# Mixture stage: four low halves of late expert weights made by GpSimd

## The diff under test

GpSimd makes the low halves of the late pieces 7, 10, 13 and 15 (second matrix of expert 4, second of expert 5, first and second of expert 6, the last half of the columns each). It takes two instructions for one: the raw half is scaled in place, then the high half is subtracted. Pieces 7 and 10 come ahead of the product of the gate weights in GpSimd's queue, 13 and 15 behind it. VectorE makes the other thirteen, two in each expert where it had three or two. TensorE's products wait for GpSimd's pieces on a semaphore of their own. The gate weights are turned at experts 4 and 5, where it was 1 and 2.

```diff
@@ -91,6 +91,7 @@
     PER = 2 * CHUNKS
     LATE = ([(e, 0, half) for e in (READY, READY + 1) for half in range(2)] + [(e, 1, half) for e in (READY, READY + 1) for half in range(2)]
             + [(e, which, half) for e in range(READY + 2, E) for which in range(2) for half in range(2)])
+    POOLED = (7, 10, 13, 15)
 
     def __init__(self, a, raw, slots, arena, sem):
         self.a = a
@@ -111,12 +112,21 @@
         self.late_loaded = [sem(f"w_late_loaded{i}") for i in range(2)]
         self.hi_done, self.lo_done = sem("w_hi_done"), sem("w_lo_done")
         self.late_hi, self.late_lo = sem("w_late_hi"), sem("w_late_lo")
+        self.pool_lo, self.pool_scaled = sem("w_pool_lo"), sem("w_pool_scaled")
 
     def low_done(self, e, chunks):
 
         if e >= READY:
-            return self.late_lo, self.LATE.index((e, chunks // self.CHUNKS - 1, 1)) + 1
+            n = self.LATE.index((e, chunks // self.CHUNKS - 1, 1)) + 1
+            return self.late_lo, n - sum(i < n for i in self.POOLED)
         return self.lo_done, self.PER * e + chunks
+
+    def wait_pool(self, pe, e, which):
+
+        last = self.LATE.index((e, which, 1)) if e >= READY else 0
+        n = sum(i <= last for i in self.POOLED)
+        if any(i in self.POOLED for i in (last - 1, last)):
+            pe.wait_ge(self.pool_lo, n)
 
     def part(self, e, which, n, c0, width):
 
@@ -178,6 +188,18 @@
         dve.wait_ge(self.late_hi, i + 1)
         dve.scalar_tensor_tensor(self.part(e, which, 1, c0, HALF), self.raw[e, which][:, c0:c0 + HALF], EXPERT_SCALE[which],
                                  self.part(e, which, 0, c0, HALF), ALU.mult, ALU.subtract).then_inc(self.late_lo, 1)
+
+
+    def pool_low(self, pool, n):
+
+        i = self.POOLED[n]
+        e, which, half = self.LATE[i]
+        c0 = half * HALF
+        pool.wait_ge(self.late_hi, i + 1)
+        raw = self.raw[e, which][:, c0:c0 + HALF]
+        pool.tensor_scalar(raw, raw, EXPERT_SCALE[which], None, ALU.mult).then_inc(self.pool_scaled, 1)
+        pool.wait_ge(self.pool_scaled, n + 1)
+        pool.tensor_tensor(self.part(e, which, 1, c0, HALF), raw, self.part(e, which, 0, c0, HALF), ALU.subtract).then_inc(self.pool_lo, 1)
 
 
 class Ranking:
@@ -2393,11 +2415,14 @@
         stored = sem("c_stored")
         block = stack.enter_context(nc.Block())
 
+        POOLED_FIRST = 2
+        WEIGHTS_AT = 4
         HIGH_START = 4
         LOW_START = 3
         HIGH_EARLY = 2
         HIGH_PER = (3, 3, 2, 2, 2, 2, 0, 0)
-        LOW_PER = (3, 3, 3, 2, 2, 2, 2, 0)
+        LOW_PER = (2, 2, 2, 2, 2, 2, 1, 0)
+        LOW_ORDER = [i for i in range(len(expert_w.LATE)) if i not in expert_w.POOLED]
 
         def slots_of(buf, b):
 
@@ -2444,7 +2469,10 @@
         def _(pool):
 
             pool.memset(gw_one[:, :, :, :], 0.0).then_inc(gw_done, 1)
-            settle(pool, passed, (probs_step, 3), (gw_done, 1))
+            settle(pool, passed, (gw_done, 1))
+            for n in range(POOLED_FIRST):
+                expert_w.pool_low(pool, n)
+            settle(pool, passed, (probs_step, 3), (expert_w.pool_lo, POOLED_FIRST))
             pool.tensor_tensor(gw.rearrange("p b (e c) -> p (b e) c", c=CAP), gather.rearrange("p b (e c) -> p (b e) c", c=CAP),
                                probs.rearrange("p b e -> p (b e)").unsqueeze(2).to_broadcast([T, B * E, CAP]),
                                ALU.mult).then_inc(gw_done, 1)
@@ -2452,6 +2480,10 @@
             for i in range(SINGLE):
                 e = FULL + i
                 pool.tensor_copy(gw_one[:, i, 0:B * B:B + 1, :], gw[:, :, e * CAP:(e + 1) * CAP]).then_inc(gw_done, 1)
+            settle(pool, passed, (gw_done, 2 + SINGLE))
+            for n in range(POOLED_FIRST, len(expert_w.POOLED)):
+                expert_w.pool_low(pool, n)
+            settle(pool, passed, (expert_w.pool_lo, len(expert_w.POOLED)))
             for pair in range(B // 2):
                 rows = slice(2 * pair, 2 * pair + 2)
                 settle(pool, passed, (mom_done, pair + 1))
@@ -2482,6 +2514,7 @@
                     pe.matmul(ps[:, 0:GW], bias[:, :], pick[:, ef:ef + GF].unsqueeze(2).to_broadcast([P, GF, ES]), start=True, stop=False)
                     if g == 0:
                         pe.wait_ge(*expert_w.low_done(e, expert_w.CHUNKS))
+                        expert_w.wait_pool(pe, e, 0)
                     for i in range(GF):
                         for k in range(KD):
                             c0 = k * FF + (g * GF + i) * P
@@ -2492,6 +2525,7 @@
             def second(e):
 
                 pe.wait_ge(*expert_w.low_done(e, expert_w.PER))
+                expert_w.wait_pool(pe, e, 1)
                 pe.wait_ge(h_lo_done, first_use(e, GROUPS - 1) + 1)
                 for k in range(KD):
                     at_least(pe, y_taken[k], e)
@@ -2568,8 +2602,8 @@
             for e in range(E):
                 if e + 1 < E:
                     first(e + 1)
-                if 1 <= e <= SINGLE + 1:
-                    turn_weights(e - 1)
+                if WEIGHTS_AT <= e <= WEIGHTS_AT + SINGLE:
+                    turn_weights(e - WEIGHTS_AT)
                 if e == FULL:
                     turn_full()
                 second(e)
@@ -2624,8 +2658,8 @@
                         expert_w.late_high(act, i)
                 if e >= 1:
                     rows(e - 1)
-                if 2 <= e <= SINGLE + 2:
-                    turned_weights(e - 2)
+                if WEIGHTS_AT < e <= WEIGHTS_AT + SINGLE + 1:
+                    turned_weights(e - WEIGHTS_AT - 1)
             act.wait_ge(y_turned, 1)
             act.activation(y_n[:, 0:2, :], half_ps[0][0:FSLOTS, :].rearrange("p (b d) -> p b d", b=2), ACT.Identity).then_inc(y_n_done[0], 1)
             rows(E - 1)
@@ -2679,7 +2713,7 @@
                     if (e, g) == (0, 0):
                         probabilities()
                     for i in chunks_of(LOW_PER, LOW_START, e, g):
-                        expert_w.late_low(dve, i)
+                        expert_w.late_low(dve, LOW_ORDER[i])
                 if e >= 1:
                     rows(e - 1)
             dve.wait_ge(y_turned, 2)
```

## What the kernel has to compute

```python
probs = softmax(x @ Wr + br); topk_p, topk_e = top_k(probs, 2)
cap = int(T / E * 1.25)                      # 17 slots an expert and batch
buf = x scattered to its slots               # (E, B * cap, C); tokens over capacity dropped
h = relu(einsum('enc,ech->enh', buf, W1) + b1)
y = einsum('enh,ehc->enc', h, W2) + b2
y_tok = y[slot of each token and choice] * p
x = layernorm(x + y_tok.sum over the two choices)
```

## The kernel as it stood

| what | value |
|---|---|
| median of 3 runs | 357.83 us (357.34 to 358.65) |
| profiled execution | 357.81 us |
| span of its slowest core (core 5) | 356.0 us; the eight cores 345.5 to 356.0 |
| busy over the span: TensorE, VectorE, ScalarE, GpSimd | 86%, 70%, 60%, 31% |
| VectorE busy, 320 to 330 and 330 to 340 us | 10.00 of 10 us in both |
| TensorE busy, 320 to 330 and 330 to 340 us | 7.29 and 10.00 of 10 us |
| GpSimd busy, 320 to 340 us | 0 |

### One profiled run, no edit

How to read it: one execution, slowest core, us unless ns; L and a number is a source line. 1 busy time by engine, 2 the same in 40 slices (tenths; PEclk the granted TensorE clock), 3 DMA queues, 4 the chain that set the end, 5 groups by cost and what they waited for, 6 DMA issues and landing times. The chain is left out here.

```text
span 356.0 us, 8300 instructions; the slowest of 8 cores (345.5 to 356.0 us)
## 1 busy us (share of the span) xinstructions
PE 305.5 (86%) x3130; PEld 228.4 (64%) x3130; DVE 248.7 (70%) x640; ACT 214.2 (60%) x465; POOL 110.1 (31%) x196
## 2 busy tenths in 40 slices
PE   0949898998979999869969899999989979876992
PEld 0934356887976478535646676667656857666991
DVE  0645760846536984877668897888788895789954
ACT  1366895635126641358568786788577883597730
POOL 0150001552146401103265546554243641140002
PEclk9978999999689999999969999999999996999998
DMA  6963123020030000410510304021030723299101
GB/s 162 298 171 130 16 103 120 12 109 3 0 120 0 3 0 2 133 77 2 186 58 0 120 3 121 1 79 44 0 121 0 283 75 120 49 323 312 34 4 52
DMA packets 19935, 30.62 MB, mean 86 GB/s; under 512 B 1748, under 2 KB 16068, under 8 KB 19896
## 3 DMA queue, kind: packets, MB, share of 16 engines
q1 hardware_dynamic: 19896, 30.10, 26.6%
HBM read 29.64 MB, written 0.46 MB: 85 GB/s over the span
## 5 line engine op out<-in xcount | busy, mean ns | idle before, releaser
L2285 POOL TENSOR_SCALAR arena<-arena,p_rec 112x375 f32<-112x375 f32 x64 | 45.7, 714 | 80.3 <-DVE p_rec L2088 80.3
L2064 DVE CUSTOM_DVE_ANT_0 arena<-b_s,arena 112x375 f32<-112x375 f32 x64 | 34.5, 541 | 12.8 <-PE b_s L1674 9.8
L1684 PE MATMUL pair<-ident,arena 112*125 112x112 f32 x192 | 35.4, 297 | 7.1 <-POOL arena L2285 6.3
L1684 PEld LDWEIGHTS pair<-ident,arena 112*125 112x125 f32 x192 | 28.2, 196 | 18.5 <-POOL arena L2285 8.3
L1906 ACT ACTIVATE arena<-arena,neg_max 112x375 f32<-112x375 f32 x64 | 38.8, 607 | 0.4 <-DVE neg_max L2064 0.4
L1913 ACT ACTIVATE arena<-pair 125x336 f16<-125x336 f32 x64 | 28.6, 447 | 17.4 <-PE pair L1684 17.2
L79 PE MATMUL b_pb<-arena 128*128 128x375 f16 (+2 forms) x100 | 35.4, 354 | 1.9 <-DVE arena L2033 1.2
L81 PE MATMUL b_pb<-arena 128*128 128x375 f16 (+2 forms) x100 | 35.2, 352 | 0.0
L80 PE MATMUL b_pb<-arena 128*128 128x375 f16 (+2 forms) x100 | 35.1, 351 | 0.0
L2093 DVE TENSOR_TENSOR arena<-pair,arena 125x336 f16<-125x336 f32 x64 | 31.7, 497 | 2.5 <-ACT arena L1913 2.1
L1205 POOL TENSOR_SCALAR_AFFINE_SELECT sm<-sm 112x448 f32<-112x448 f32 x16 | 9.4, 602 | 46.6 <-ACT sm L884 46.4
(11 more groups left out here) (363 smaller groups left out, 983.0 us busy)
## 6 DMA issues: line engine op xcount, KB each, us to landing
w_raw<-in_L_ffn_W_dram SPq DMA_DIRECT2D x10, 1024.0 KB, 6.1
arena<-in_L_ffn_W_dram SPq DMA_DIRECT2D x6, 1024.0 KB, 7.2
head_stage<-in_L_xattn_Wkv_dram SPq DMA_DIRECT2D x2, 1024.0 KB, 10.3
ff<-in_L_attn_w_dram SPq DMA_DIRECT2D x2, 1024.0 KB, 5.4
arena<-in_ctx_dram SPq DMA_DIRECT2D x4, 375.0 KB
a_turned<-in_wq_turned_dram SPq DMA_DIRECT2D x2, 512.0 KB, 7.1
a_turned<-in_wk_turned_dram SPq DMA_DIRECT2D x2, 512.0 KB, 9.6
ff<-in_L_attn_wv_dram SPq DMA_DIRECT2D x1, 1024.0 KB, 11.1
```

What stands on the lines that cost most here:

```text
L1684: mm = pe.transpose(t_ps[h % 2][0:JP, t * T:(t + 1) * T], p32[:, h % 4, t * JP:(t + 1) * JP], ident[0:T, 0:T])
L2064: dve.tensor_tensor_reduce(s_neg[:, h % 4, :], s_ps[h % 2][0:T, 0:S2], mask_bias[:, par, :], -1.0, 3.4e38, ALU.add, ALU.min, neg_max[:, h ...
L2285: pool.tensor_scalar(p32[:, h % 4, :], p32[:, h % 4, :], p_rec[:, h % 4:h % 4 + 1], 0.0, ALU.mult, ALU.add).then_inc(p_norm_done, 1)
```

## A guess before measuring

VectorE was taken to set the mixture stage's pace, taking turns with GpSimd: 2.3 us lost per pooled half, 9 for four, 6 staying after about a third off, plus the turn's under 1; predicted 363.5 us, range 357.0 to 368.5.

## On the chip

The kernel now needs 0.71% more time.

The changed kernel takes 359.76 us (median of 20 runs), the kernel before 357.34 us in the same runs. The ratio is 1.0071, with a 95% interval of 1.0042 to 1.0101: slower by about 2.5 us.

What follows compares the result with a forecast made beforehand.

Steps and rivals of the forecast that it cites:

- VectorE's queue bounds the stage: Mixture stage: VectorE sets the pace; TensorE waits 2.7 us in two waits for output rows queued behind three low halves.
- the two engines take turns: Mixture stage: an instruction of GpSimd and a low half of VectorE exclude each other, read from rows of the profile before.
- 3.5 us lost on VectorE's queue for each pooled half: Per low half moved: GpSimd's 4.3 us less two 0.4 us gaps; 1.2 come back, 2.3 lost, 9 us for four.
- The scaling was put at 1.9 us: GpSimd's first instruction per low half: 1.9 us for 1,024 columns, by the per-column time of 714 ns for 375.
- The subtraction was put at 2.4 us: GpSimd's second instruction per low half: 2.4 us for 1,024 columns, by the per-column time of 876 ns for 375.
- a third of the loss would fall where VectorE waits anyway, or be bought back by the thinner order: Mixture stage: about a third of the 9 us falls in VectorE's waits for TensorE or is regained by thinner low halves.
- the late turn costs under 1 us: Turning the gate weights later leaves a TensorE wait for a stretch without one, costing under 1 us.
- The strongest way to the other side: If the engines overlap freely, TensorE's 2.7 us of waits and some smaller ones go, less the turn: 355.5 us.

## Looking back

### Why the prediction was right in its direction and wrong in its size

**The main cause.** GpSimd's scalings and subtractions hold VectorE's low halves up, so VectorE's queue, which sets the pace of the mixture stage, became no shorter by giving away four low halves. On cores without a fall of the clock or a pause of TensorE in the stage, the fourteen low halves left in it (one of them ahead of the first expert) take 23.7 us where eighteen took 22.3, and the stage takes 42.0 us where it took 39.0. With GpSimd's eight instructions left out and all else as changed, the same fourteen take 17.5 us and the stage's median over the cores falls from 42.0 to 38.7 us (39.3 before the change). With the eight instructions put beside a VectorE that makes all its low halves as before, into tiles that nobody reads, the eighteen take 31.4 us and the stage 47.9. The change made the kernel slower by 0.7% (ratio 1.0071, interval 1.0042 to 1.0101), about 2.5 us; the forecast, 363.5 us, was 5.7 over the kernel before.

**That VectorE's queue bounds the stage: held.** Before the change TensorE waited 2.7 us in two waits for output rows that stood behind low halves. After it, the same wait is 5.7 us in three on a core without such marks. The stage is 42.0 us on all eight cores, also where TensorE's clock fell, which is how a stage looks that TensorE does not set.

**That the two engines take turns: held for the subtractions, and for the scalings only in part.** It was read from two places of the trace before. The trace after shows it with each subtraction but the last, behind which no low half came: low halves of 2.69, 2.61 and 2.61 us beside 1.21 alone. Beside the scalings low halves were held up too, but less than a turn would take (below). VectorE's instructions with one operand in PSUM are not held up (0.42 to 0.44 us with and without GpSimd). The Trainium skill, "SBUF — State Buffer", section "Who interferes with whom", has the rule: an instruction of VectorE with two SBUF inputs and one of GpSimd that reads SBUF contend for a shared port, and the second to issue blocks. For the subtractions the trace agrees, with the numbers just given.

**The step that failed: 3.5 us lost on VectorE's queue for each pooled half.** That is what GpSimd's two instructions were to take from VectorE for one low half. Measured in the changed kernel it is 6.2 us for four (23.7 less the 17.5 without GpSimd's work), 1.55 us each, and 1.21 us come back. The net is 0.34 us each and 1.4 us for four, where 2.3 and 9 were forecast. With VectorE making all its low halves as before, the same work of GpSimd cost 9.1 us (31.4 less 22.3), 2.3 each: the price depends on how many low halves it meets. Three things made the term too large:

- The scaling was put at 1.9 us, 1.5 after a gap of 0.4 in VectorE's work, from an average of 375-column scalings (0.71 us) of which some had themselves been held up (the median is 0.59, the longest 1.98). And it does not hold VectorE for its whole span. A scaling of 2.82 us delayed the next low half by 0.34 us only, and that low half then ran its 1.21 us inside the scaling's span. Over the four scalings the delays are 0.34, 0.29, 0.74 and 0.49 us, 1.9 in all, not 1.5 each.
- The subtraction was put at 2.4 us, 2.0 after the gap; it delayed the next low half by 1.48, 1.40 and 1.40 us.
- The fourth subtraction began while VectorE's last low half ran, so it had none to delay.

**That a third of the loss would fall where VectorE waits anyway, or be bought back by the thinner order, so that 6 of 9 us stay: did not hold.** (The forecast of 5.7 us is a little less than these 6 and the turn's "under 1" add up to.) On a core without falls or pauses VectorE is idle for only 0.5 us of the first 29 us of the stage before, and 0.6 after; there were next to no waits to fall into. On five cores, where the clock fell or TensorE paused, 0.5 to 1.8 us of the loss did fall into such waits, but the stage was no shorter there.

**That the late turn costs under 1 us: held by itself.** With the gate weights turned late and all else as before, the stage is 39.84 to 39.99 us on the three cores whose clock stayed up, 0.9 to 1.0 over the 38.97 of before.

**How the stage came to 3.0 us.** The net of 1.4 us and the turn's 0.9 make 2.3, near the 2.4 us between the medians of the times, but that is luck: the trace adds up otherwise. These rows are the place where the stage is decided (core 1, after; the stage starts at 305.83):

```profile
332.31 1.70 DVE L189 SCALAR_TENSOR_TENSOR w_split<-w_raw,w_split 128x1024 f16<-128x1024 f32 x1
333.93 0.28 DVE L2687 TENSOR_SCALAR y_t<-l_slots,columns 128x68 f32<-128x68 f32 x1
334.36 0.19 PE L79 MATMUL l_small<-e_h_hi,w_part 128*128 128x68 f16 x1 [1.10 <-DVE y_t L2687]
```

VectorE takes the rows of expert 4 at +28.1 us, 2.9 later than before, and right behind that TensorE's last wait for rows ends, at +28.5 on all eight cores. Up to this point VectorE has made thirteen low halves in 22.4 us where it had made sixteen in 19.8. All the delays stand ahead of it, but only three of the four low halves that were given away: 2.6 of the 2.9 us. From the rows of expert 4 to the end of the stage it is 13.8 us before and 13.9 after. Both late turns stand ahead of this last wait, the second right before its 1.1 us, and VectorE's idle 0.6 us leaves next to nothing that it waited for; so the trace after shows no cost of the turn. No run has the change with the early turn.

**The strongest way to the other side** was that the engines overlap freely. Without GpSimd's work the stage is 37.1 us on its best core, 1.9 under the best before. So the relief of VectorE is worth something by itself; a place for the four low halves that does not hold VectorE up was not tried.

### What to carry to other kernels

Giving work of a saturated engine to an idle one helps only if the two can run at once: before moving it, look in the trace for a place where both already work on SBUF, and compare one instruction's length there with its length alone. The price of such a move is not the length of the new instruction but the delay of the instruction next to it; take that delay from rows, form by form, count how many victims there are, and add up only to the point where another engine waits last: what is saved behind it comes too late. When "busy" stays level while the number of instructions falls, look at the mean of one.

### What the runs showed of the hardware that was not expected

**The two forms of GpSimd hold VectorE differently.** A 1,024-column subtraction with two SBUF inputs delays the next low half by 1.40 to 1.48 us where one of the hidden values stands between, and by 1.94 us where two low halves stood back to back (4.28 us for two that took 2.34 before, with GpSimd's work put on tiles that nobody reads). A scaling of the same columns with one input lets a low half through on its way: a low half that started at 310.37 (core 1 of the changed kernel) was delayed 0.34 us and ended at 311.92, while the scaling's span ran from 309.79 to 312.61. The Trainium skill, "SBUF — State Buffer", section "SBUF: two separate sides", says that whichever starts first has the port for the whole instruction. For the subtraction the rows agree; for the scaling they do not, and the measurement decides. GpSimd's spans in the profile are rough, so this rests on the low half: with 0.34 us of delay it went on 0.92 us after the scaling had started, and by the 0.59 us that 375 columns take I estimate 1.6 us of work for the scaling's 1,024. Whether the scaling is executed in pieces is not shown.

**A fallen clock need not cost anything.** Two cores of the changed kernel over the same stretch of the stage, in which TensorE begins again after its longest wait (windows: length, then busy times by engine, granted clock, DMA share, GB/s). Core 0:

```profile
318.93:320.93 2.00, 1.02 (x19) 1.05 (x20) 2.00 (x4) 1.90 (x3) 2.00 (x1) 0.56 0.90 248
320.93:322.93 2.00, 2.00 (x42) 1.98 (x40) 2.00 (x3) 0.71 (x2) 1.92 (x2) 0.59 1.05 363
```

Core 1:

```profile
315.83:317.83 2.00, 1.02 (x33) 1.05 (x34) 2.00 (x4) 1.72 (x4) 2.00 (x1) 1.00 1.14 298
317.83:319.83 2.00, 2.00 (x65) 1.96 (x62) 2.00 (x3) 0.71 (x3) 1.92 (x2) 1.00 0.98 378
```

On core 0 the granted clock is 0.56 to 0.59, near the lower of its two levels (1.2 GHz), after a wait of TensorE, and 42 matmuls pass in the second window where core 1 makes 65 at 2.4 GHz. Both stages are 42.0 us, since TensorE catches up ahead of its next wait for VectorE, which is 0.45 us on core 0 and 1.75 on core 1. Before the change such a fall cost a core some 0.9 us (39.87 and 39.94 us where it fell, 38.97 where not): there TensorE had only one later wait for rows to catch up in, of 0.5 us.
